# Moving GpSimd's adding DMA from the end of one slot to the beginning of the next

**Profiler page.** How to read it: one execution, slowest core, us unless ns; L and a number is a source line. 1 busy time by engine, 2 the same in 40 slices (tenths; PEclk the granted TensorE clock), 3 DMA queues, 4 the chain that set the end, 5 groups by cost and what they waited for, 6 DMA issues and landing times. The chain is left out here.

```text
span 2455.1 us, 32770 instructions
## 1 busy us (share of the span) xinstructions
PE 2342.8 (95%) x10816; PEld 1062.9 (43%) x10816; DVE 2037.1 (83%) x2660; ACT 1999.8 (81%) x3458; POOL 1885.4 (77%) x1414
## 2 busy tenths in 40 slices
PE   4399999999999999999999999999999999999997
PEld 2144444444444444444444444444444444444443
DVE  4689898988979889898988989889897877777764
ACT  5888878888788888879879788988878888877963
POOL 2887878778787878878878787778877777778763
PEclk9699999999999999999999999999999999999999
DMA  4377677777877777677797677776699666667745
GB/s 155 89 194 202 166 193 204 189 201 185 269 203 200 201 203 185 162 212 202 210 277 197 171 196 189 212 201 179 167 266 249 171 181 171 147 171 198 180 108 133
DMA packets 244202, 465.64 MB, mean 190 GB/s; under 512 B 16448, under 2 KB 37952, under 8 KB 244032
## 3 DMA queue, kind: packets, MB, share of 16 engines
q1 hardware_dynamic: 174400, 329.32, 38.4%
q0 software_dynamic: 69632, 134.23, 32.8%
HBM read 307.25 MB, written 156.24 MB: 189 GB/s over the span
## 5 line engine op out<-in xcount | busy, mean ns | idle before, releaser
L470 PE MATMUL banks<-n_hi,w_hi 128*128 128x512 f16 x3584 | 1362.4, 380 | 64.0 <-POOL n_lo L889 61.2
L470 PE MATMUL banks<-n_lo,w_hi 128*128 128x512 f16 x3584 | 1362.2, 380 | 0.0
L470 PE MATMUL banks<-n_hi,w_lo 128*128 128x512 f16 x3584 | 1361.6, 380 | 0.0
L560 ACT ACTIVATE n<-xs,coef 128x128 f32<-128x128 f32 x2048 | 856.7, 506 | 74.6 <-DVE coef L741 74.6
L542 ACT ACTIVATE banks<-banks,bias,z_scale 128x512 f32<-128x512 f32 x512 | 362.4, 745 | 263.6 <-DVE banks L666 259.4
L470 PEld LDWEIGHTS banks<-n_hi,w_hi 128*128 128x128 f16 x3584 | 351.3, 98 | 493.7 <-issue 45.4
L470 PEld LDWEIGHTS banks<-n_hi,w_lo 128*128 128x128 f16 x3584 | 351.5, 98 | 425.5 <-issue 4.4
L470 PEld LDWEIGHTS banks<-n_lo,w_hi 128*128 128x128 f16 x3584 | 351.4, 98 | 421.6 <-issue 3.2
L712 DVE SCALAR_TENSOR_TENSOR gated<-banks,threshold,gated 128x1024 f32<-128x1024 f32 x256 | 328.4, 1283 | 112.9 <-ACT banks L550 110.0
L883 POOL DMA_DIRECT2D gated<-out_t x192 | 235.6, 1227 | 208.8 <-DVE gated L712 204.9
L723 DVE BATCH_NORM_STATS2 stats<-xs 128x6 f32<-128x256 f32 x1024 | 353.8, 414 | 19.0 <-DMA xs<-x_t 12.3
(11 more groups left out here) (72 smaller groups left out, 1918.6 us busy)
## 6 DMA issues: line engine op xcount, KB each, us to landing
out_t<-gated SPq DMA_DIRECT2D x256, 512.0 KB, 5.9
xs<-out_t SPq DMA_DIRECT2D x192, 512.0 KB, 6.0
gated<-out_t POOLq DMA_DIRECT2D x192, 512.0 KB, 7.1
xs<-x_t SPq DMA_DIRECT2D x64, 512.0 KB, 6.0
gated<-x_t POOLq DMA_DIRECT2D x64, 512.0 KB, 7.4
landed<-w_t SPq DMA_DIRECT2D x26, 512.0 KB, 4.6
w_split<-split_hi SPq DMA_DIRECT2D x84, 128.0 KB, 5.0
w_split<-split_lo SPq DMA_DIRECT2D x84, 128.0 KB, 2.0
```

The costliest lines, as they stand in the source:

```text
L470: last = nc.tensor.matmul(banks[:, bank(step, phase, e // 2).start + e % 2, :], w[:, phase, e, k * P:(k + 1) * P], n[:, quarter, k, :], st ...
L560: last = nc.scalar.activation(of_sample(to, s), of_sample(src, s), ACT.Identity, scale=coef[:, b % 2, 0, col:col + 1], bias=coef[:, b % 2, ...
```

**Old kernel.**

| what | value |
|---|---|
| time, median of 3 | 2457.64 us (2455.68 to 2459.0) |
| profiled execution, its own time | 2456.69 us |
| profiled execution, span | 2455.1 us |
| TensorE matmuls (PE) busy | 2342.8 us, 95% |
| VectorE (DVE) busy | 2037.1 us, 83% |
| ScalarE (ACT) busy | 1999.8 us, 81% |
| GpSimd (POOL) busy | 1885.4 us, 77% |
| mean granted TensorE clock | 0.988 |

**Reference program.**

```python
# x: (64, 16, 8, 1024) f32; W: (1024, 1024), b: (1024,), threshold 0.1, one set for each layer
def _gn(v, G=32, eps=1e-5):                  # group norm without weights
    g = v.reshape(B_, H_, W_, G, C_ // G)
    m = jnp.mean(g, axis=(1, 2, 4), keepdims=True)
    s = jnp.var(g, axis=(1, 2, 4), keepdims=True)
    return ((g - m) / jnp.sqrt(s + eps)).reshape(v.shape)
...
    gate = jax.nn.sigmoid(jnp.einsum('bcnd,ed->bcne', coeffs, W) + b)
    gated = coeffs * gate
    return jnp.where(jnp.abs(gated) < threshold, jnp.float32(0.0), gated)
...
for i in range(4):
    x = x + conv_i(_gn(x))
```

**Patch.** In GpSimd's program the call `add(*post)` moves from behind the low halves and differences of the slot of the `keep` to the beginning of the slot after it. The coefficients and the weight combinations of the slot of the `keep` now stand ahead of the add; the low halves and differences of the next slot stand behind it as they did. In SyncE's program each store of a sum moves one slot later, and so comes behind the loads of x of that slot. Both loops get one slot more, so that the last add and the last store are still issued.

```diff
@@ sync
-            for slot in range(-SLOTS, SLOTS * steps + 5):
+            for slot in range(-SLOTS, SLOTS * steps + 6):
                 step, r = divmod(slot, SLOTS)
                 for at in placed(slot, LOAD_SLOT):
                     load_x(*at)
-                post = post_of(slot - 3)
+                post = post_of(slot - 4)
                 if post:
                     store_sum(*post)
@@ gpsimd
-            for slot in range(-SLOTS, SLOTS * steps + 2):
-                step, r = divmod(slot, SLOTS)
+            for slot in range(-SLOTS, SLOTS * steps + 3):
+                post = post_of(slot - 2)
+                if post:
+                    add(*post)
                 for split in splits_of(slot, LOW_SLOT):
...
                     if t == T4:
                         t4(at, b)
-                post = post_of(slot - 1)
-                if post:
-                    add(*post)
                 for at, b in placed(slot, AGGREGATE_SLOT):
                     coefficients(BATCHES * at + b)
                 for prep in preps_of(slot, COMBINE_SLOT):
                     combine(*prep)
```

**Predicted.** TensorE was taken to bound the kernel. A likely gain of 12 x 0.1 = about 1 us over the weight preparations, with stores and tail costing nothing, led to 2456.5 us, range 2447 to 2462.

**Outcome.** The kernel now needs 2.3% more time.

The change made the kernel slower: 2514.18 us (median of 6, 2499.09 to 2525.74) against 2455.3 us for the kernel before (median of 6), a ratio of 1.0231 with a 95% interval of 1.0193 to 1.027, which leaves open whether the loss is more than 2%. The profiled execution has a span of 2516.4 us against 2455.1 us, 61.3 us more.

What follows compares the result with a forecast made beforehand.

Steps and rivals of the forecast that it cites:

- TensorE bounds the kernel: Matmuls from 130 us on: they waited only 22.3 us, 12 times, each for a low half that GpSimd makes.
- the change moves little past anything: GpSimd's order: unchanged in most slots; only a coefficient batch per step and some weight combinations move; most keep waiting (264.1 us) stays.
- the combination's gain is taken back: GpSimd's weight combination: 1.24 us fits into the keep wait, 3.50 us idle swallows it; 0 to 0.3 us left per preparation.
- the strongest way to a gain: VectorE's weight halves start earlier, held less; 1.24 us reaches TensorE in 12 preparations: 15 us, 2442 us; over 0.2% faster: 0.25.
- the stores cost nothing: SyncE's later stores: no cost; VectorE waited for a store 7.1 us, 3 times; most only swap with a ready load.
- the tail: End of the kernel: order stays the same, as GpSimd has no other work left there; no time gained or lost.
- The other side: Outcome against practically no change: VectorE's weight halves held less, 15 us gained, 2442 us; chance of over 0.2% faster: 0.25.

**Why the prediction was wrong.**

The forecast was 2456.5 us, practically no change; measured were 2514.18 us, a ratio of 1.0231 to the kernel before.

**The main cause.** Of the eight adds of a step, that of slot 13, the last slot, is the one without which there is no loss. It used to be issued while GpSimd waited for VectorE's statistics anyway; behind the coefficients it stands in front of the difference `t_b`, which GpSimd makes in slot 0 of the next step. In the step that was looked at, `t_b` ended 1.21 us after the start of VectorE's low half in slot 0, instead of 0.40 us. ScalarE's high half, which releases GpSimd's next low half, ended 0.92 to 0.93 us after that start in both kernels. So GpSimd's next low half was released before `t_b` was done, and VectorE's low half, which reads two operands from SBUF, took 6.85 us instead of 1.49 us and ended only behind GpSimd's run. VectorE's next statistics and GpSimd's coefficients came some 4 us later, and TensorE waited a second time, 2.3 us or more, in ten of the twelve steps that have a weight combination in slots 1 and 4. With that one add at its old place and all else changed the kernel took 2448.24 us. With all adds as changed, and GpSimd's next low half made to wait until VectorE's is done, it took 2471.79 us, and the second wait was gone from every step: that the low half is held is a cause of the loss, not a sign of it.

The Trainium skill, "SBUF — State Buffer", section "SBUF: two separate sides", says that VectorE and GpSimd share a pair of ports as an exclusive lock, that a VectorE instruction with two SBUF inputs contends with a GpSimd one that reads SBUF, and that whichever starts first gets the pair for the whole instruction. The trace agrees on which instructions are held: VectorE's sums and gatings that read PSUM never took over 1.29 us, while its low halves with both operands in SBUF took up to 7.2 us. On the length the measurement decides: the low half was held not for one instruction of GpSimd but across `t_b`, the next low half and a weight combination.

**Right: TensorE bounds the kernel, and waits nearly only for GpSimd's low halves, in steps with weight preparation (work on the next layer's weights, twelve times in all).** From 130 us on those waits were 22.3 us before and 56.1 us after, and after 2.1 us for VectorE's low halves came on top. The whole loss is TensorE's too: 35.8 us more idle time and 24.9 us more busy time make 60.7 of the 61.3 us. The busy time rose because the granted clock fell behind 15 of its 25 gaps, against 2 of 12 before (0.66 and 0.78 in two stretches behind a wait of 2.52 us, which cost some 1.7 us on top of it). The prediction had no term for that.

**Wrong, the step that failed: "the change moves little past anything".** The prediction named both things that move, a coefficient batch in slot 13 of each step and a weight combination in some slots, but put a price on the combination alone. The batch got no term and no reason, and what GpSimd's later instructions do to VectorE was not asked. With that single add moved past the batch the kernel took 2468.91 us, 0.67% more than before, and with all else changed and that add at its old place none of the loss was left (2448.24 us).

**Wrong: that the combination's gain is taken back.** The prediction had the combination fitting into the wait for the keep, saving 1.24 us, and then 3.50 us of idle time swallowing that, which left 0 to 0.3 us for each weight preparation. With the adds of slots 13 and 1 moved together the kernel took 2445.75 us, against 2468.91 us with that of slot 13 alone: 23.2 us over 12 preparations, 1.9 us each. TensorE's waits from 130 us on came to 13.9 us, against 29.6 us with the one add and 22.3 us before. The idle time behind it did not swallow it, presumably because VectorE's next low half of the weights is held less: in slot 1 of all twelve steps it took 3.52 to 3.73 us with the two adds moved, against 4.74 to 4.95 us with the one. That was not tested by itself. It is what the prediction had named as the strongest way to a gain, and put at 15 us.

**Right: the stores cost nothing.** With the stores alone a slot later the kernel took 2453.55 us, ratio 0.9994 (0.9983 to 1.0005).

**Right: the tail.** From VectorE's last sum of products to the end it took 2455.1 - 2438.91 = 16.2 us before and 2516.4 - 2500.07 = 16.3 us after.

**The other side, as the prediction saw it, was only a gain.** It had read a low half of the weights on VectorE as held for 10.29 us, and took the hold as something that the change could ease. In the kernel before, that instruction lies beside four tensor instructions of GpSimd in a row (1226.29 to 1235.64 us) and ends 1.08 us behind the last of them. It could have warned that a change of GpSimd's order must also be read for the gaps that it closes.

**What stays open.** The add of slot 13 alone holds one of the twelve steps, the whole change ten. With the other adds moved too, `t_b` ends some 0.1 us later still against VectorE's low half, which shows in the kernel with the add of slot 13 put back as well (0.50 instead of 0.40 us). That is enough: with the one add moved `t_b` ended 0.10 to 0.20 us after ScalarE's high half in the eleven steps that were not held, and with the whole change 0.28 us or more in the ten that were. With the adds of slots 13 and 1 moved together only one step was held, so what tips the others is among the remaining six; which of them does it, and how, was not tried. Each of these counts comes from one profiled execution. The changed kernel's times spread over 27 us, those of the kernel before, measured beside it, over 7 us; whether the number of held steps varies from one execution to the next was not looked at.

**What to carry to other kernels.**

When a change moves an instruction on GpSimd, look not only at who waits for GpSimd but also at the gaps between its tensor instructions: here VectorE's instructions with two SBUF operands ran in them. The DMA issue cost nothing while it stood inside a wait, and behind that wait it delayed what follows, by enough (`t_b` ended 0.8 us later) to close such a gap. On the other hand, independent work put ahead of an instruction that waits can fill the wait: the weight combination ahead of the add of slot 1 was worth 23 us, measured with the add of slot 13 moved as well.

**What the runs showed of the hardware.**

The hold is all or nothing. In seven profiled executions (the kernel before, the one after, and five kernels with parts of the change), VectorE's low half of slot 0 was held in 59 steps, that is, it took 5.62 to 7.21 us, and in each of them `t_b` ended at least 0.22 us after the high half of ScalarE that releases GpSimd's next low half. In the other 158 (of 31 steps in each execution, the first left out) it ended at most 0.21 us after it, or earlier, and the low half took at most 2.33 us. A hundredth of a microsecond decides over three microseconds and more. That agrees with GpSimd keeping what VectorE needs when its next tensor instruction is already released, and giving it up when it is not; how it does so is not shown. The records of GpSimd are rough, but this difference repeats from step to step.

A DMA that GpSimd issues between two of its tensor instructions did not by itself let VectorE in. In the held step the record of `t_b` ended at 1229.15 us and that of the next low half began at 1229.42 us, 0.27 us later, with the issue between them. In the same step of the kernel with the add of slot 13 alone moved that stretch was 0.28 us, and there VectorE did get in (2.19 us). So not the length of the stretch decided.

Holds of 5.6 to 6.0 us in steps without a weight combination in slots 1 and 4 cost TensorE nothing: the kernel with the adds of slots 13 and 1 moved has 13 of them, none of its 13 waits of TensorE lies in one of those steps, and it took 2445.75 us, less than before. In the steps with that combination every hold was followed by a second wait of TensorE, 2.0 us or more. That VectorE's other work in the step makes the difference is argued, not tested.
